# Angle stage: one VectorE sum for two columns of query-key products, with four product places

## The diff under test

The product goes to one of four places of `prod` and counts on a semaphore of its own, `multiplied`; TensorE waits for it, instead of for the sum, to take the `p_q` place again. The sum is left out in columns 0, 2 and 4. In columns 1, 3 and 5 one operation sums that column and the one before it, and column 6 is summed alone. A chunk so has four sums, and `scored` counts four.

```diff
--- before.py
+++ after.py
@@ -1614,7 +1614,7 @@
         self.b = sb("cb", [P, 2, H, J]) if b is None else b
         self.g = sb("cg", [P, 2, H, J])
 
-    def piece(self, n, dve, order, c, same, end, scored, exp_in, exped, shares):
+    def piece(self, n, dve, order, c, same, end, scored, exp_in, exped, shares, per=J):
 
 
         i, m, z, f, a, same = c.slot(2), self.m, self.z, self.f, self.a, self.wide(same)
@@ -1626,7 +1626,7 @@
         else:
             order.land(self.at)
         if n == 1:
-            dve.wait_ge(scored, c.count(J, J))
+            dve.wait_ge(scored, c.count(per, per))
             self.at = order.put(dve.tensor_tensor_scan(self.flat(m[:]), self.flat(self.neg[:]), self.flat(self.A[:, i]), 0.0, ALU.add, ALU.max))
         elif n == 2:
             self.at = order.put(dve.tensor_tensor(f[:, :, 1:], m[:, :, 0:J], self.neg[:, :, 1:], ALU.add))
@@ -2823,6 +2823,10 @@
 
 
 
+PRODUCTS = 4
+PAIRS = {1: 0, 3: 2, 5: 4, 6: 6}
+
+
 def angle(k):
 
     nc, A = k.nc, k.a
@@ -2837,7 +2841,7 @@
         edge = sb("edge", [P, RING, J, D])
         xt = sb("xt", [P, 2, 4 * D])
         q = sb("q", [P, 3, D])
-        prod = sb("prod", [P, 2, D])
+        prod = sb("prod", [P, PRODUCTS, D])
         st = sb("st", [P, UB, J, KEPT_A])
         z, y, e, o = sb("z", [P, RING, J, D + 1]), sb("y", [P, 2, J, D]), sb("e", [P, RING, J, D]), sb("o", [P, RING, J, D])
         gate = sb("gate", [P, 2, 4, J])
@@ -2858,7 +2862,7 @@
         rec_in, got_in, own_in, edge_in = ring("rec_in", UB), ring("got_in", RING), ring("own_in", UB), ring("edge_in", RING)
         kept, put_out = ring("kept", UB), ring("put_out", RING)
         w_in, turned, copied, made, v_out = [sem(x) for x in ("w_in", "turned", "copied", "made", "v_out")]
-        exp_in, exped, scored, passed = [sem(x) for x in ("exp_in", "exped", "scored", "passed")]
+        exp_in, exped, multiplied, scored, passed = [sem(x) for x in ("exp_in", "exped", "multiplied", "scored", "passed")]
         state_done, begun = sem("state_done"), sem("begun")
         in_order = [sem(f"in_order{i}") for i in range(2)]
         gate_in, gate_out, gated, part_in, mixed, resid = [
@@ -2985,7 +2989,7 @@
                 def product(c, j):
 
                     m, r = p_q[three(c, j)], p_o[two(c, j)]
-                    wait(pe, scored, c.count(J, j - 2))
+                    wait(pe, multiplied, c.count(J, j - 2))
                     pe.matmul(m[:, 0:QKV], k.ones_bf[:], b_qkv[:], start=True, stop=False)
                     wait(pe, v_out, c.count(J, j - 1))
                     pe.matmul(r[:, 0 : D + 1], k.ones_bf[:], b_own[:], start=True, stop=False)
@@ -3006,7 +3010,7 @@
                 pe.wait_ge(w_in, 16 * len(w_loads))
                 walk(k, pe, one, SCORE + 1, 0, 1)
 
-                pe.wait_ge(scored, k.NB * J)
+                pe.wait_ge(scored, k.NB * len(PAIRS))
                 pe.wait_ge(v_out, k.NB * J)
                 pe.wait_ge(mine_in, 16)
                 pe.transpose(p_q[2][:, 0:D], mine[:], k.ident[:]).then_inc(f_turned, 1)
@@ -3108,11 +3112,15 @@
                 def products(c, j):
                     i = three(c, j)
                     dve.wait_ge(v_out, c.count(J, j + 1))
-                    at["prod"] = order.put(dve.tensor_tensor(prod[:, two(c, j), :], q[:, i, :], p_q[i][:, D : 2 * D], ALU.mult))
+                    dve.tensor_tensor(prod[:, j % PRODUCTS, :], q[:, i, :], p_q[i][:, D : 2 * D], ALU.mult).then_inc(multiplied, 1)
 
                 def reduce(c, j):
-                    order.land(at["prod"])
-                    dve.tensor_reduce(co.A[:, c.slot(2), :, 1 + j : 2 + j], heads(prod[:, two(c, j), :], W), AX.X, ALU.add).then_inc(scored, 1)
+                    if j not in PAIRS:
+                        return
+                    a = PAIRS[j]
+                    dve.wait_ge(multiplied, c.count(J, j + 1))
+                    dve.tensor_reduce(co.A[:, c.slot(2), :, 1 + a : 2 + j].rearrange("p h n -> p n h"),
+                                      prod[:, a % PRODUCTS : j % PRODUCTS + 1, :].rearrange("p n (h w) -> p n h w", h=H), AX.X, ALU.add).then_inc(scored, 1)
 
                 def keep(c, j):
                     i = c.slot(UB)
@@ -3134,7 +3142,7 @@
                         ins.then_inc(state_done, 1)
 
                 def level(n, c):
-                    co.piece(n, dve, order, c, field(c, SAME), field(c, END), scored, exp_in, exped, None)
+                    co.piece(n, dve, order, c, field(c, SAME), field(c, END), scored, exp_in, exped, None, len(PAIRS))
 
                 def logit(n, c):
                     g = gate[:, c.slot(2), 0]
```

## The computation

```python
def _L3_gnn_ref(edge_state, lg_edge_index, angle_emb, Wq, bq, Wk, bk, Wv, bv, We, ...):
    q = (edge_state @ Wq + bq).reshape(N, H, D)
    k = (edge_state @ Wk + bk).reshape(N, H, D)
    v = (edge_state @ Wv + bv).reshape(N, H, D)
    e = (angle_emb @ We).reshape(-1, H, D)
    k_e = k[src] + e
    v_e = v[src] + e
    alpha = jnp.einsum('ehd,ehd->eh', q[dst], k_e) / jnp.sqrt(jnp.float32(D))
    m = jax.ops.segment_max(alpha, dst, num_segments=N)
    a = jnp.exp(alpha - m[dst])
    z = jax.ops.segment_sum(a, dst, num_segments=N)
    out = jax.ops.segment_sum((a / z[dst])[:, :, None] * v_e, dst, num_segments=N)
    ...
```

## The kernel as it stood

| | us |
|---|---|
| median of 3 runs | 6205.95 (6201.86 to 6206.48) |
| the profiled execution: its time, and its span | 6208.25, 6206.5 |
| busy over the span: TensorE, VectorE, ScalarE, GpSimd | 4555.3, 5311.7, 4684.9, 3807.2 |
| VectorE's product (L3111) in the trace, 392 times | from 5090.0 to 6109.8 |
| VectorE's sum (L3115), 392 times | from 5090.4 to 6110.3 |

### Profiler output for the unedited kernel

One profiled execution on the slowest core, in us unless ns is written; L12 is line 12 of the kernel. 1 busy time (PEld: TensorE's weight loads), 2 busy tenths in 40 slices (PEclk: granted clock), 3 DMA queues, 4 the chain that ended last, 5 costly groups with the idle time before them and its releaser, 6 DMA issues. The chain is left out here.

```text
span 6206.5 us, 117591 instructions
## 1 busy us (share of the span) xinstructions
PE 4555.3 (73%) x28601; PEld 3550.6 (57%) x28601; DVE 5311.7 (86%) x27217; ACT 4684.9 (75%) x14268; POOL 3807.2 (61%) x3876
## 2 busy tenths in 40 slices
PE   4143333332999988999969999949996769888883
PEld 2022222221888877888856766646654547666662
DVE  8857777774999987999969999967776859999998
ACT  7017878784999987999959999955554647888886
POOL 3047777762777737666456666437763445777775
PEclk9555555555999999999989999979998989999997
DMA  9277555553888855666546777646656964444442
GB/s 194 43 60 138 125 134 128 131 123 94 230 254 241 247 178 173 215 205 216 185 148 197 206 202 202 193 137 206 206 191 221 298 214 139 156 160 152 165 152 75
DMA packets 608006, 1075.90 MB, mean 173 GB/s; under 512 B 263699, under 2 KB 370014, under 8 KB 607192
## 3 DMA queue, kind: packets, MB, share of 16 engines
q1 hardware_dynamic: 476056, 787.63, 39.8%
q0 software_dynamic: 129920, 280.46, 20.8%
q10 hardware_dynamic: 1344, 0.30, 0.0%
HBM read 564.38 MB, written 530.59 MB: 176 GB/s over the span
## 5 line engine op out<-in xcount | busy, mean ns | idle before, releaser
L2069 POOL DMA_INDIRECT xs<-tab,rec x1176 | 1156.6, 984 | 358.5 <-issue 319.1
L2199 ACT ACTIVATE st<-xs,cb 128x128 f32<-128x128 f32 x2352 | 814.4, 401 | 1.3 <-DVE cg L1646 1.3
L2333 DVE SCALAR_TENSOR_TENSOR st<-st,cg 128x128 f32<-128x128 f32 x2352 | 716.1, 345 | 38.1 <-ACT st L2199 33.4
L2126 PE MATMUL p_y<-w_all,xt 128*128 128x258 f32 x2352 | 725.0, 391 | 31.2 <-DVE cA L2298 30.6
L2207 ACT ACTIVATE z<-p_a 128x384 f32<-128x384 f32 x1176 | 573.8, 488 | 116.7 <-PE p_a L1955 104.7
L1455 POOL DMA_INDIRECT in<-in_x,rec x392 | 384.8, 982 | 405.5 <-DMA rec<-meta 286.7
L2298 DVE CUSTOM_DVE_ANT_0 junk<-p_y,xs 128x129 f32<-128x129 f32 x2352 | 581.8, 284 | 16.0 <-PE p_y L2126 13.9
L1074 PE MATMUL p_m<-b_rows,ones_bf 3*128 3x512 bf16 x224 | 100.0, 447 | 650.8 <-ACT z L1117 650.8
L887 ACT ACTIVATE o<-y,norm 128x127 f32<-128x127 f32 (+1 forms) x1176 | 514.1, 488 | 5.0 <-DVE norm L881 4.8
L1955 PE MATMUL p_a<-ident,st 128*128 128x128 f32 x2352 | 468.3, 281 | 65.2 <-DVE st L2333 60.7
L2190 ACT ACTIVATE xt<-p_t 128x256 f32<-128x256 f32 (+1 forms) x1221 | 448.6, 368 | 82.6 <-PE p_t L2110 78.7
(11 more groups left out here) (788 smaller groups left out, 16283.7 us busy)
## 6 DMA issues: line engine op xcount, KB each, us to landing
states<-st SPq DMA_DIRECT2D x168, 910.0 KB
own<-tab SPq DMA_DIRECT2D x168, 448.0 KB
tab<-o SPq DMA_DIRECT2D x168, 448.0 KB
runs<-run SPq DMA_DIRECT2D x112, 448.0 KB, 6.5
tab<-out SPq DMA_DIRECT2D x112, 448.0 KB
x<-tab SPq DMA_DIRECT2D x112, 448.0 KB
xd<-tab SPq DMA_DIRECT2D x168, 192.0 KB, 3.9
angles<-st SPq DMA_DIRECT2D x56, 532.0 KB, 2.8
```

What stands on the lines that cost most here:

```text
L2069: pool.indirect_dma_start(xs[:, i, j, 0:D], None, table, bass.IndirectOffsetOnAxis(ap=rec[:, i, SRC, j : j + 1], axis=0)).then_inc(got_in[ ...
L2126: ins = pe.matmul(p_y[two(c, i)][:, 0 : H * X1], xt[:, four(c, i), 0:D], k.w_qk[:], start=True, stop=True)
L2199: ins = act.activation(state_of(r, j)[:, h, :], xs[:, c.slot(UB), j, 0:D], ACT.Copy, scale=co.b[:, c.slot(2), h, j : j + 1])
L2333: ins = dve.scalar_tensor_tensor(mine[:, h, :], prev[:, h, :], co.g[:, c.slot(2), h, j : j + 1], mine[:, h, :], ALU.mult, ALU.add)
```

## On the chip

Run time stayed within half a per cent, up by 0.17%.

The changed kernel takes 6213.92 us against 6204.0 us for the kernel before, medians of 40 runs each; the ratio is 1.0017 with a 95% interval of 1.0012 to 1.0022. That is 7 to 14 us more, middle 10 us. The change made the kernel slower, by 0.12% to 0.22%.

The account below looks back on a forecast made before the run. The prediction took VectorE's stream to bound the angle stage. Over 56 chunks, adjacent dependent steps cost 20 us and paired sums save some 7, so 13 us slower: 6218 us, range 6202 to 6231.

Parts of the forecast that it names:

- VectorE sets the stage's pace: Middle of the angle stage: VectorE is busy 200.00 of 200 us, so the stage moves with its stream.
- What a pair saves: VectorE's sums: one of 256 elements replacing two of 128 saves 0.04 us, three pairs 0.12 a chunk, some 7 us in all.
- What the neighbours cost: Columns 0, 2 and 4: dependent small steps become adjacent, each place costing 0.12 us more, 0.36 us a chunk, 20 us.
- The earlier release of the PSUM place sets nothing: TensorE in the angle stage: releasing the PSUM place earlier only shortens waits of TensorE that set nothing.
- The size: Whole kernel: 20 us lost at adjacent dependent steps minus 7 us saved by paired sums, 13 us slower.

## Review

### Why the prediction was right

The prediction added 13 us to the 6205.95 us measured before, which gives 6219, and named 6218 us. Measured were 6213.92 us against 6204.0 us, 10 us slower (7 to 14).

The main cause of the slowdown is that taking a sum out of three columns made neighbours of small operations of which the second needs the first. Three kernels show it, timed beside the kernel before, which took 6198.76 us there. With the old seven sums and nothing changed but that three of them stood one step later, so that the same three pairs became neighbours, the kernel took 6220.35 us. With the paired sums kept and other, independent work put between those steps, it took 6183.89 us. The same reordering with the old seven sums did nothing (6198.7 us, ratio 0.9998). So the distance between dependent steps decides the sign; it is neither the order as such nor the sum of 256 elements. Nor is it that short operations stand in a row: seven short ones that don't need each other start 0.07 us apart in the trace of before. What stays open is whether the time goes to the result itself or to the semaphore that announces it: in every run the second step needs the one and waits for the other. The paired sums weren't run with the old release of the PSUM place; alone the earlier release changed nothing.

- **VectorE sets the stage's pace.** Held. It was busy 200.00 of 200 us in the middle, and every change of its stream, from -0.22 to +0.43 us a chunk, showed in the time.
- **What a pair saves.** The prediction said 0.04 us a pair, 0.12 us a chunk: it took 0.08 us off each sum's duration, because the next operation starts that much before the sum's end. Measured: 0.145 us a chunk (sums of 1.327 us became 1.182), and a sum of 256 elements holds the engine for 0.33 us where two of 128 held it for 0.38. So this term was slightly too small. The Trainium skill, "Vector Engine (DVE) Microarchitecture Reference", section "Measured stream behaviour on trn2", gives about 75 ns for each instruction after overlap, measured on integer streams, by which three instructions less would save an estimated 0.22 us; the trace shows less, and the measurement decides.
- **What the neighbours cost.** The prediction said 0.12 us at each of three places, 0.36 us a chunk; measured were 0.117, 0.117 and 0.118, in sum 0.352. (The reciprocal held the engine for 0.111 us before and not for the 0.08 of the other steps, but grew as much.) An independent operation starts 0.07 to 0.09 us before the one ahead of it ends; one that needs its result starts about 0.03 us after the end. The Trainium skill, "VectorE: DVE Perf Modes", section "The DRAIN you can't avoid", says that the next operation doesn't start before the pipe is empty, that one which isn't held starts earlier, and that in a test with eight copies a semaphore after each cost nothing extra. The early start of independent operations agrees with the second of these. No run here repeats the test with copies; here, moving three sums by one step, so that three second steps wait for a result just made, cost 0.43 us a chunk.
- **The earlier release of the PSUM place sets nothing.** Held. With that part alone the kernel took 6201.58 us against 6198.76 us (ratio 0.9996 to 1.0014). TensorE's weight loads wait 28 us less for VectorE in the middle of the changed kernel's stage (37.0 became 8.6) and 30 us more for ScalarE's copy (158.6 became 188.5).
- **The size.** The prediction's terms make 0.24 us a chunk; measured were 0.231. That this is so close is partly luck. The two terms come to 0.207, and 0.024 us stand in operations that it didn't count, mainly these: the dependent steps themselves grew by 0.042 and a copy shrank by 0.025. It also counted all 56 chunks. The first seven add nothing, so the stage grew by 10.6 us and not by 56 x 0.231 = 12.9. This makes most of the 3 us by which the forecast was high, within the measurement's interval.

### What to carry to other kernels

On a full engine an operation that stands between a step and the step that needs its result can work as a spacer, and taking it away can cost more than it saved: here 0.12 us at each place against 0.05 us saved by each pair. Before fusing or moving operations, list what stands between every two dependent steps afterwards and put independent work there; with that, the same paired sums made the kernel faster (ratio 0.9977). Releasing a buffer earlier for TensorE, which wasn't the limit here, took its waits away and gained no time.

### What the runs showed of the hardware that was not expected

- The shares' reciprocal held VectorE for 0.414 us in the kernel before and 0.369 us where it followed directly on another reciprocal. With the same new order but a sum between the two reciprocals it took 0.410 us. No run isolates this.
- Durations alone mislead at this size. In the changed kernel most VectorE operations are recorded 2 to 5 ns longer, but the distances between the starts are the same: the gate's mix (`y`) takes 332 and 335 ns, while it holds the engine for 1.783 and 1.779 us a chunk. The next two fences are its groups between 5200 and 6000 us (busy us, mean ns), before and after.

```profile
L3175 DVE SCALAR_TENSOR_TENSOR y<-st,gate,y 128x128 f32<-128x128 f32 x301 | 96.6, 332 | 0.0
```

```profile
L3183 DVE SCALAR_TENSOR_TENSOR y<-st,gate,y 128x128 f32<-128x128 f32 x301 | 97.4, 335 | 0.0
```
